# A two-layer network on one core: the products beside the scan of the first stage dealt out over other steps

**Trace summary.** The page is one execution under the profiler, slowest core; times in us unless marked ns, Lnnn a source line. Parts: engine busy times, 40 slices in busy tenths (PEclk is TensorE's granted clock), DMA queues, the critical chain, the costliest instruction groups (busy, mean ns, idle before and its releaser), DMA issues. The chain is left out here.

```text
span 2579.7 us, 84906 instructions
## 1 busy us (share of the span) xinstructions
PE 2353.9 (91%) x33704; PEld 1342.0 (52%) x33704; DVE 1827.7 (71%) x4072; ACT 1583.4 (61%) x3942; POOL 1143.2 (44%) x1302
## 2 busy tenths in 40 slices
PE   6888669999999999999999999999999996899988
PEld 2333246666666666666666666666666652333323
DVE  4455568878788888778887887888787773465653
ACT  4555247777767777777677777767777762244433
POOL 1222156555555555555555555555555540022220
PEclk8888789999999999999999999999999996799988
DMA  1000032223222222223222232222222221000000
GB/s 61 0 1 1 0 95 58 52 57 73 54 58 54 66 70 51 55 51 83 55 56 54 59 75 50 58 54 70 63 57 54 48 45 36 1 1 1 5 4 9
DMA packets 200550, 115.89 MB, mean 45 GB/s; under 512 B 31840, under 2 KB 191456, under 8 KB 199904
## 3 DMA queue, kind: packets, MB, share of 16 engines
q1 hardware_dynamic: 200160, 110.45, 18.1%
HBM read 23.22 MB, written 1.05 MB: 9 GB/s over the span
## 5 line engine op out<-in xcount | busy, mean ns | idle before, releaser
L1484 POOL TENSOR_TENSOR qka<-qkc,qks 128x512 f32<-128x512 f32 x384 | 487.8, 1270 | 485.8 <-DVE qks L1537 483.6
L1491 POOL TENSOR_TENSOR qkr<-qka,rnc 128x512 f32<-128x512 f32 x384 | 412.7, 1075 | 57.0 <-POOL rnc L1488 0.3
L1182 PE MATMUL PS<-wqkv,xst 128*128 128x512 f32 x768 | 395.3, 596 | 19.1 <-DMA xst<-X 17.3
L1394 ACT ACTIVATE oT<-PS 128x256 f32<-128x256 f32 x384 | 148.1, 386 | 366.0 <-PE PS L1277 366.0
L1530 DVE TENSOR_TENSOR qkc<-PS,rc 128x512 f32<-128x512 f32 x384 | 263.0, 685 | 121.3 <-ACT qksq L1361 117.3
L1203 PEld LDWEIGHTS PS<-vv,pT 64*32 64x32 f32 x9216 | 128.8, 106 | 306.7 <-issue 303.7
L1537 DVE TENSOR_TENSOR qks<-PS,rs 128x256 f32<-128x256 f32 x768 | 285.6, 413 | 0.0
L1543 DVE TENSOR_REDUCE ssr<-qksq 128x8 f32<-128x512 f32 x384 | 258.7, 674 | 0.0
L1216 PE MATMUL PS<-ident,qkr 128*128 128x128 f32 x1536 | 251.8, 286 | 1.1 <-DVE qks L1537 1.1
L1367 ACT ACTIVATE qkT<-PS 128x512 f32<-128x512 f32 x384 | 228.1, 594 | 19.1 <-PE PS L1216 18.5
L1361 ACT ACTIVATE qksq<-PS 128x512 f32<-128x512 f32 x384 | 223.2, 581 | 13.4 <-PE PS L1182 13.1
(11 more groups left out here) (251 smaller groups left out, 4552.1 us busy)
## 6 DMA issues: line engine op xcount, KB each, us to landing
vv<-vrow SPq DMA_DIRECT2D x768, 65.0 KB, 2.1
vv<-vrow SPq DMA_DIRECT2D x576, 32.5 KB, 1.9
wqkv<-in_wqkv SPq DMA_DIRECT2D x24, 384.0 KB, 3.6
xst<-X SPq DMA_DIRECT2D x192, 32.0 KB, 1.9
fx<-XA SPq DMA_DIRECT2D x48, 128.0 KB, 2.7
vv<-vrow SPq DMA_DIRECT2D x192, 16.2 KB, 1.8
wog<-in_wo SPq DMA_DIRECT2D x24, 128.0 KB, 2.5
w<-in_w SPq DMA_DIRECT2D x6, 341.0 KB, 3.0
```

What stands on the lines that cost most here:

```text
L1182: pe.matmul(PS[:, BQK[u % 2], :], xst[:, tile, :], wqkv[:, g, 0:2 * GW], start=True, stop=True).then_inc(qk_mm, 1)
L1484: pool.tensor_tensor(qka[:, slot], qkc[:, slot], qks[:, slot], ALU.add).then_inc(add_done, 1)
L1491: pool.tensor_tensor(qkr[:, slot].rearrange("p a h d -> p (a h) d"), qka[:, slot].rearrange("p a h d -> p (a h) d"), rnc[:, slot].unsqueez ...
```

**Starting point.**

| | before |
|---|---|
| time, median of 3 runs | 2578.57 us (2576.46 to 2579.35) |
| the profiled execution: time, span | 2581.6 us, 2579.7 us |
| PE busy over the whole span | 2353.9 us (91%) |
| VectorE (DVE), ScalarE (ACT), GpSimd (POOL) busy | 1827.7, 1583.4, 1143.2 us |
| mean granted clock of TensorE over the span | 0.954 |
| first `weigh` of the scan begins | 62.58 us |
| second, third, fourth sample's first `weigh` begins | 124.17, 193.11, 258.02 us |

**Computes.**

```python
h = _layernorm(x, axis=-1) * (1 + ca) + sa
x = x + ga * _L0_attn_ref(h, ...)

def _L0_attn_ref(input_tensor, Wx, Wz, conv_w, conv_b, Wb, Wc, Wdt, b_dt, log_a, d_param, gn_w, gn_b, Wout):
    x = input_tensor @ Wx.T
    z = input_tensor @ Wz.T
    x = jax.nn.silu(_causal_conv(x, conv_w, conv_b))       # 4 taps
    b = (x @ Wb.T).reshape(bsz, seq, HEADS, STATE)          # 8 heads, state 64
    c = (x @ Wc.T).reshape(bsz, seq, HEADS, STATE)
    dt = jax.nn.softplus(x @ Wdt.T + b_dt)
    xh = x.reshape(bsz, seq, HEADS, HEAD_DIM)               # head dim 32
    a = -jnp.exp(log_a)
    # scan: state = exp(dt*a) * state + dt*b (x) xh;  y_t = c_t . state
    y = _ssd_scan(xh, b, c, dt, a)
    y = y + d_param[None, None, :, None] * xh
    mean = y.mean(axis=(1, 3), keepdims=True)
    var = y.var(axis=(1, 3), keepdims=True)
    yn = (y - mean) / jnp.sqrt(var + EPS)
    yn = yn * gn_w.reshape(1, 1, HEADS, HEAD_DIM) + gn_b.reshape(1, 1, HEADS, HEAD_DIM)
    return (yn.reshape(bsz, seq, INNER) * jax.nn.silu(z)) @ Wout.T
```

**Patch.** The mixer's `pieces` are put on other steps, with the same work in them. B and C products of the next sample (`project_bc`), which stood on steps 11, 12, 13 and three on step 15, and for the sample itself on steps 1 and 7, now stand on steps 4, 7, 9, 11, 12 and 13, and 1 and 3. `project_dt` moves from step 4 to 5, `columns` (which transposes the running sums) from step 6 to 8, and VectorE's `dt_in` and `dt_sums`, which feed it, from steps 4 and 5 to 6 and 7. The two halves of `inputs_T` move from step 5 to step 15 and to step 0 of the next sample. The norm and output projection of the sample before (`head_sums`, `head_norms`, the `gst` and `wout` products, `residual`) move one step earlier. AHEAD goes from 5 to 4 (and `spread` behind the step's scores), LAG for the last pair of heads from 4 to 3, and `ALONE` from 60 to 53. ScalarE takes the convolution's SiLU ahead of the gates' SiLU, except for the first sample. ScalarE's `pieces` follow TensorE's order and are left out below.

```diff
--- before.py
+++ after.py
@@ -91,7 +91,7 @@
 
 
 
-        AHEAD, LAG = 5, 4
+        AHEAD, LAG = 4, (4, 3)
         SCAN = B * STEPS_A
         END = SCAN + 12
         BAB, BG, BY = 0, 2, 4
@@ -198,7 +198,7 @@
 
         MOD_OPS = 1 + 2 * (2 + 2 * 6)
         BC = 2 * PAIRS
-        ALONE = SCAN - 4
+        ALONE = SCAN - STEPS_A + 5
 
         def norm(b, after):
             return NORMS.index((b, after))
@@ -307,7 +307,7 @@
                     pe.wait_ge(w_ready, k - 1 if k > ALONE else k)
                 if k == ALONE + 1:
 
-                    pe.wait_ge(ln_vr, 3 * norm(B - 2, 1) + 1)
+                    pe.wait_ge(bc_ready, BC * B)
                 for q in range(2):
                     r = SN * q
                     mm = pe.matmul(PS[:, scored(k) + q, 0:L - i * P], bcT[r:r + SN, b % 2, 0, m, i * P:(i + 1) * P],
@@ -341,90 +341,95 @@
             def pieces(s, g):
 
                 f, e, d = s + 1, s + 2, s - 1
+                if g == 0 and 0 < s < B:
+
+                    if f < B:
+                        pe.wait_ge(xpad_ready, FM * f + 1)
+                    else:
+                        pe.wait_ge(bc_ready, BC * s + 5)
+                    inputs_T(s, 1, Z[0])
                 if g == 1 and s < B:
-                    pe.wait_ge(bc_ready, BC * s + 6)
+                    if s:
+                        pe.wait_ge(xdt_ready, 2 * s + 1)
+                    else:
+                        pe.wait_ge(bc_ready, 6)
                     project_bc(s, 6, Z[2])
                 if g == 2 and f < B:
-                    pe.wait_ge(bc_ready, BC * s + 6)
-                    if s == 0:
+                    if s:
+                        pe.wait_ge(xdt_ready, 2 * s + 2)
+                        pe.wait_ge(xpad_ready, FM * f + 2)
+                    else:
                         pe.wait_ge(cols_ready, 3)
+                        pe.wait_ge(bc_ready, 6)
                     project(f, 1, Z[0:2])
-                if g == 4 and f < B:
+                if g == 3 and s < B:
                     pe.wait_ge(bc_ready, BC * s + 7)
-                    project_dt(f, Z[2])
-                if g == 5 and f < B:
-                    pe.wait_ge(zs_ready, FM * (f + 1))
-                    inputs_T(f, 0, Z[0])
-                    inputs_T(f, 1, Z[1])
-                if g == 5 and d >= 0:
+                    project_bc(s, 7, Z[2])
+                if g == 4 and d >= 0:
                     pe.wait_ge(gn_steps, GN_OPS * d + 12)
                     pe.matmul(PS[:, BY, 0:2 * FM], grpm[:], gst[:].rearrange("p a b -> p (a b)"),
                               start=True, stop=True).then_inc(gs_mm, 1)
-                if g == 6 and f < B:
-                    columns(f, Z[2])
-                if g == 7 and s < B:
-                    if f < B:
-                        pe.wait_ge(cols_ready, 3 * (f + 1))
-                    else:
-                        pe.wait_ge(bc_ready, BC * s + 7)
-                    project_bc(s, 7, Z[2])
-                if g == 7 and d >= 0:
+                if g == 4 and f < B:
+                    pe.wait_ge(zs_ready, FM * f + 1)
+                    pe.wait_ge(xc_ready, FM * (f + 1))
+                    project_bc(f, 0, Z[0])
+                if g == 5 and f < B:
+                    pe.wait_ge(bc_ready, BC * s + 8)
+                    project_dt(f, Z[2])
+                if g == 6 and d >= 0:
                     pe.wait_ge(gn_steps, GN_OPS * (d + 1))
                     for m in range(FM):
                         mm = pe.matmul(PS[:, BY, :], wout[:, m, :], zs[:, d, m, :], start=(m == 0), stop=(m == FM - 1))
                     mm.then_inc(wout_mm, 1)
+                if g == 7 and f < B:
+                    pe.wait_ge(zs_ready, FM * (f + 1))
+                    project_bc(f, 1, Z[1])
                 if g == 8 and d >= 0:
                     if f < B:
-                        pe.wait_ge(xdt_ready, 2 * f + 1)
+                        pe.wait_ge(bc_ready, BC * f + 1)
+                    elif s < B:
+                        pe.wait_ge(xdt_ready, 2 * B)
                     mean(d, 1, Z[0])
+                if g == 8 and f < B:
+                    columns(f, Z[2])
                 if g == 9 and e < B:
-                    if d >= 0:
-                        pe.wait_ge(ln_cent, norm(d, 1) + 1)
-                    else:
-                        pe.wait_ge(xdt_ready, 2 * f + 1)
-                    mean(e, 0, Z[0])
+                    pe.wait_ge(bc_ready, BC * f + 2)
+                    mean(e, 0, Z[1])
+                if g == 9 and f < B:
+                    pe.wait_ge(cols_ready, 3 * (f + 1))
+                    project_bc(f, 2, Z[2])
                 if g == 10 and d >= 0:
-                    if f < B:
-                        pe.wait_ge(xdt_ready, 2 * f + 2)
-                    var(d, 1, Z[1])
+
+                    var(d, 1, Z[0])
+                if g == 11 and e < B:
+                    var(e, 0, Z[1])
                 if g == 11 and f < B:
-                    pe.wait_ge(ln_cent, norm(e, 0) + 1 if e < B else norm(d, 1) + 1)
-                    project_bc(f, 0, Z[0])
-                if g == 11 and e < B:
-                    pe.wait_ge(bc_ready, BC * s + 8)
-                    var(e, 0, Z[2])
+                    pe.wait_ge(bc_ready, BC * f + 3)
+                    project_bc(f, 3, Z[2])
                 if g == 12 and f < B:
                     if d >= 0:
                         pe.wait_ge(ln_vr, 3 * norm(d, 1) + 1)
-                    else:
-                        pe.wait_ge(xdt_ready, 2 * f + 2)
-                    project_bc(f, 1, Z[1])
+                    project_bc(f, 4, Z[0])
                 if g == 13 and f < B:
-                    if e < B:
-                        pe.wait_ge(ln_vr, 3 * norm(e, 0) + 1)
-                    else:
-                        pe.wait_ge(bc_ready, BC * s + 8)
-                    project_bc(f, 2, Z[2])
+                    pe.wait_ge(bc_ready, BC * f + 4)
+                    project_bc(f, 5, Z[2])
                 if g == 14 and e < B:
-                    pe.wait_ge(bc_ready, BC * f + 2)
+
+                    pe.wait_ge(bc_ready, BC * f + 5)
                     project(e, 0, Z[0:2])
                 if g == 15 and f < B:
-                    if e < B:
-                        pe.wait_ge(xpad_ready, FM * (e + 1))
-                    else:
-                        pe.wait_ge(bc_ready, BC * f + 2)
-                    project_bc(f, 3, Z[0])
-                    project_bc(f, 4, Z[1])
-                    pe.wait_ge(bc_ready, BC * f + 3)
-                    project_bc(f, 5, Z[2])
+                    pe.wait_ge(bc_ready, BC * f + 6)
+                    inputs_T(f, 0, Z[2])
 
             def step(k):
+                for u in range(2):
+                    n = k - LAG[u]
+                    if 0 <= n < SCAN and n // NT % PAIRS == 2 * u + 1:
+                        outputs(n)
+                if 0 <= k < SCAN:
+                    scores(k)
                 if (k + AHEAD) % NT == 0 and k + AHEAD < SCAN:
                     spread((k + AHEAD) // NT)
-                if 0 <= k - LAG < SCAN and (k - LAG) // NT % 2:
-                    outputs(k - LAG)
-                if 0 <= k < SCAN:
-                    scores(k)
                 if k >= 0:
                     pieces(*part(k))
 
@@ -487,11 +492,12 @@
                         act.wait_ge(conv_steps, TAPS * (FM * (b - 1) + m + 1))
                     act.activation(xpad[:, m, TAPS - 1:TAPS - 1 + L], PS[:, banks[m], :], ACT.Copy).then_inc(xpad_ready, 1)
 
-            def silus(b, banks):
-                silu_table(nc)
+            def gates_out(b, banks):
                 for m in range(FM):
                     act.wait_ge(xz_mm, 2 * FM * b + FM + m + 1)
                     act.activation(zs[:, b, m, :], PS[:, banks[m], :], ACT.Silu).then_inc(zs_ready, 1)
+
+            def convolved(b):
                 if b >= B - 1:
 
                     act.wait_ge(gn_steps, GN_OPS * (b - B + 1) + 4)
@@ -499,7 +505,6 @@
                     act.wait_ge(conv_steps, TAPS * (FM * b + m + 1))
                     act.activation(xc[:, b % (B - 1), m, :], cacc[:, m, (TAPS - 1) % 2, :], ACT.Silu,
                                    bias=convp[:, m, TAPS:TAPS + 1]).then_inc(xc_ready, 1)
-                exp_ln_table(nc)
 
             def dt_log(b):
                 act.wait_ge(dt_steps, DT_OPS * b + 2)
...
@@ -586,7 +596,10 @@
             act.wait_ge(weights, 16 * len(REST))
             act.activation(neg_a[:, 0:1], head[:, 1:2], ACT.Exp).then_inc(ea_ready, 1)
             inputs_out(0, (5, 7))
-            silus(0, (6, 4))
+            silu_table(nc)
+            gates_out(0, (6, 4))
+            convolved(0)
+            exp_ln_table(nc)
             dt_log(0)
             bc_out(0, 0, 2)
             bc_out(0, 1, 3)
@@ -815,35 +828,36 @@
                 if g == 0 and 1 < f < B:
 
                     conv(f, 1)
+                if g == 0 and 0 < s < B:
```

(86 more changed lines are left out.)

**Effect.** Faster: a run takes 1.1% less time than it did.

| | before | after |
|---|---|---|
| time, median | 2577.66 us (2576.46 to 2579.35) | 2549.75 us (2544.09 to 2552.92) |
| ratio of the times | | 0.9889, 95% interval 0.987 to 0.9908 |
| span of the profiled execution | 2579.7 us | 2548.7 us |
| PE busy over the whole span | 2353.9 us | 2337.1 us |
| first `weigh` of the scan | 62.58 us | 56.02 us |

In a second set of five runs the changed kernel took 2550.01 us (2548.98 to 2555.23), 0.9894 of the kernel before (0.9879 to 0.9909). The change saved 28 us, where 26 were forecast. The two spans differ by 31.0 us and the ends of the mixer by 31.1 us, so in this pair of executions the whole difference lies in the mixer: 1.8 us up to the fifth `weigh`, 31.6 us between the fifth and the 49th, and 2.3 us given back behind that.

A forecast was written before the change was run, and what follows sets the result against it. The prediction took the mixer as bound by TensorE's in-order work, with its gaps and clock, not by any engine's full load. Savings of 11.6 + 9 + 5 = 26 us gave 2553 us, range 2535 to 2571.

The forecast's parts named there:

- these steps have few products: Steps 4 to 7, second sample: few products and a VectorE and ScalarE chain; `columns` matmuls stand idle for 4.69 us.
- The wait for the running sums: Mixer, `columns` waiting for running sums: put a step behind `dt_sums`, it loses nearly all of its 11.6 us.
- The rival: `columns` moved alone: VectorE's 6.4 us row between step 5 and 6 weighs holds up scores; at most 5 us gained.
- The clock: Two poor mixer stretches at 0.70 and 0.72: gaps close, full speed saves 12 us, of which 9 counted.
- The banks of the last scores: Last scores of the scan: alternating banks from step 54, not 61, saves about six waits of 0.9 us, 5 us.
- One less step of AHEAD costs nothing: Mixer scan: AHEAD one step lower costs nothing, since the decays aren't what ends the waits.

**Why the forecast held, and which of its terms did not.**

The forecast was 2553 us, 26 us less than before, put together from three terms: 11.6 us for the wait of the `columns` product, 9 us for the clock, and 5 us for the banks of the last scores. The measured times were 2549.75 and 2550.01 us in two sets, ratios 0.9889 and 0.9894 to the kernel before. The causes named in the first two terms hold. The third term was wrong, and the costs that the change brings weren't priced; that the sum still came within 4 us is partly luck, as the first two effects together were larger than priced.

**The main cause.** Before the change, TensorE, which takes its products in program order, stood in steps 4 to 8 of a sample before products that needed what VectorE still had to work out (running sums, group norm, gating), and the products behind the gap ran at half clock. The forecast said that these steps have few products. They had more matmul records than after the change (67 against 48 in the second sample); what they lacked were products that could run while VectorE worked. The change put B and C products, whose inputs are there, into these steps and moved the `columns` product behind its sums. TensorE's idle time between the fifth and the 49th `weigh` fell from 27.7 to 12.4 us, and its busy time for the same products from 156.1 to 139.7 us, with a granted clock of 0.98 instead of 0.87. The two make the 31.6 us that this stretch got shorter. Taken back alone, the two B and C products in steps 4 and 7 made the changed kernel 9 us slower in the medians (2558.8 against 2550.0 us; ratios to the kernel before 0.9922 and 0.9894, the intervals just touching) and raised its idle time to 18.9 us at about the same clock; at the full clock, the stretches from step 8 on that had to take them were 2.7 and 2.8 us longer. With the 13.5 us of the `columns` product moved alone that is most of the 28 us, as far as parts measured on different kernels can be added. The rest belongs to parts that no run takes alone: VectorE's running sums two steps later, the transposes of the inputs in other steps, the order of the SiLUs, and LAG.

**The wait for the running sums.** It was to give 11.6 us once the product stood behind other work. With that one part done alone on the kernel before, the wait was gone and the time was 2564.4 against 2577.9 us, 13.5 us less: the step holds. But the 13.5 us aren't the wait alone. Between the fifth and the 49th `weigh` idle time fell by 8.8 us, less than 11.6, since other waits grew, and 5.0 us came from the clock. The rival, that VectorE's row between two `weigh`s would hold up the next score product just as long, is refuted in size: the waits for a `weigh` did grow, but by 1.9 us (20.0 to 21.9 us).

**The clock.** It was to give 9 us, from stretches at 0.70 and 0.72 getting back to full speed. The cause holds. In the kernel before, four us with 0.06 us of TensorE work (granted clock 0.72) are followed by eight us at 0.50, which is the lower of the two levels, 1.2 GHz against 2.4. When the gap was filled with products that nobody reads, cut to the gap's length, the kernel with more work took 2567.9 instead of 2578.6 us, and the product behind the gap took 1.05 instead of 1.87 us. The page "TensorE: Matmul & The Clock Gate" of the Trainium skill (Part 1, "What's actually happening") says that a gate passes half of the clock's pulses when the array has been idle; the 0.50 behind the empty stretch agrees. In size the term stands between two executions of the changed kernel: from the fifth to the 49th `weigh` busy time fell by 16.4 us in one (156.1 to 139.7 us) and by 8.4 us in the other (to 147.7 us). Of these, the second and third sample, which the forecast meant, gave 10.6 and 7.5 us; the first sample, which it didn't count, gave 5.8 and 0.9.

**The banks of the last scores.** Alternating seven steps sooner was to save six waits of 0.9 us, 5 us. This step is wrong: the stretch of the last steps around those that differ took 28.61 us with the old setting and 28.14 us with the new, 0.5 us. The reading mistake was to take the average of 0.9 us over all waits for a `weigh` in the scan and apply it to steps in which VectorE itself is late. With the old setting TensorE waited 4.18 us for a `weigh` and then 1.63 us for the gated values, with the new one 6.60 us for the gated values, and the output projection started 3.95 and 3.96 us after the same `weigh`. The medians with the old setting were 5.4 us longer (2555.45 against 2550.01 us), but of the 3.9 us between the two profiled executions 2.9 lie behind the mixer, in a part of the program that is the same.

**"One less step of AHEAD costs nothing."** Nothing here speaks against it, but AHEAD was put back only together with the place of `spread`, and that move has a part that the forecast didn't see. With `spread` ahead of the scores, the first score product stood behind a product that waits for four decays: the first `weigh` came at 62.40 us with the old order put back, and at 56.02 us with the new. Of these 6.4 us 4.1 are left at the fifth `weigh` (76.58 and 72.53 us), as in the new order the same spread product stands ahead of the second score. Beside the kernel before it is 6.6 us at the first and 1.8 at the fifth. In the times the old order measured 2552.9 us, 3 us longer, within the uncertainty.

**What the forecast left out on the cost side.** The output projection one step earlier meets values that VectorE hasn't gated yet: 15.5 us in four waits, where one wait of 5.0 us stood before. The part from the last sample's first `weigh` to the end of the mixer is 2.3 us longer (65.5 against 63.2 us); no run ties that to these waits alone. An earlier group norm doesn't pay by itself: with the columns product and the group norm moved, but the running sums left where they were, the kernel took 2573.7 us, 9.3 us more than without the group norm's move, and the waits for a `weigh` went from 21.9 to 26.4 us and those for gated values from 5.0 to 9.1 us. VectorE's queue is how the two meet: in the second sample of that kernel the scores of step 6 were done at 140.6 us, but their `weigh` started at 146.06 us, behind the running sums and the gating, which ended at 146.02 us. The page "PSUM — Partial Sum Buffer" of the Trainium skill ("Engine vs sequencer instructions") calls VectorE's queue a strict FIFO; this trace agrees. How much of the 9.3 us those waits explain, and how much the clock, isn't separated.

**What to carry to other kernels.**

Look for the step where the other engines' chain is longest and ask which products of later work can stand there: here a gap on the in-order TensorE was paid for twice, once in its length and once in the half-speed products behind it. Price such a gap by the stretch around it (span, busy time and clock), and check it with filler products that nobody reads, cut to the gap's length, before rearranging anything: five products in a gap of 4.7 us made the kernel 10.8 us faster, and eight, which overran it, gave a difference of 3.3 us that isn't clear of noise. Don't price a wait in one stage by the average of its row over all stages; look at what ends it in that stage.

**What the runs showed of the hardware that was not expected.**

The granted clock differed between two profiled runs of the same changed kernel, with the same products in the same order. A piece of the first sample in the first run, then in the second:

```profile
88.00:92.00 4.00, 4.00 (x23) 1.85 (x23) 2.03 (x5) 2.02 (x7) 1.46 (x2) 1.00 0.02 4
```

```profile
88.00:92.00 4.00, 4.00 (x25) 2.74 (x25) 1.17 (x4) 3.12 (x10) 1.45 (x2) 0.58 0.01 4
```

In the second run TensorE is busy all the time there, as in the first, and yet at 0.58. The stretch from the fifth to the 49th `weigh` took 152.13 us in the first run and 161.38 us in the second, with idle times of 12.4 and 13.7 us: 8.0 of the 9.2 us between them are busy time, the clock. The changed kernel with the old banks, which is the same program up to the last sample, took 161.35 us there at 0.93, as the second run did. Idle time, which hardly moved between these executions, was the steadier measure of what a part of the change does. What makes the clock fall in one execution and not in the other is open.

The rest of the program moves as well. From the end of the mixer to the end of the span, where all these kernels are the same, the ten profiled executions took between 2254.6 and 2259.5 us. So two medians of few runs that differ by 5 us say little of a change in the mixer, unless the trace shows the difference in the steps that were changed.
